# Causal attention and a gated feed-forward block on eight cores: GpSimd issues the low halves' placements after the high halves have landed

## The chip, the cores and the metric

The program runs on the 8 cores of one Trainium2 chip. Every core runs the same program on its own share of the queries; no core waits for another. The metric is the device time in microseconds (us) of the slowest core.

## The reference

The input is x, one sequence of 4096 tokens with 256 channels, in float32. Two layers with a residual follow each other:

```python
x = x + attn(layernorm(x), wq, wk, wv, wo)        # 16 heads of 16 channels, causal, softmax
x = x + ffn(layernorm(x), W_r, W_k, W_v, mu_r, mu_k)

# ffn: each token is mixed with the token before it
x_prev = concatenate([zeros, x[:, :-1]])
xr = mu_r * x + (1 - mu_r) * x_prev
xk = mu_k * x + (1 - mu_k) * x_prev
out = sigmoid(xr @ W_r.T) * (square(relu(xk @ W_k.T)) @ W_v.T)
```

`layernorm` takes mean and variance over the 256 channels (eps 1e-5), and the scores are divided by 4 before the softmax.

## The kernel before, in words

**Shares.** The keys and values of all 4096 tokens are made on every core. The queries are shared: a first piece of 128 tokens (the mini run) and eight bands of 496 tokens each give every core 16 and 8 x 62 queries, each run with the token before it. The 8 main runs are taken two at a time, in four ranges R = 0 to 3. The 16 heads are taken in four groups g = 0 to 3 of four. A pair (R, g) is a unit, 16 in all.

**Chunks.** Keys and values are worked in 8 chunks of 512 tokens, 0 to 7. For each chunk: SyncE loads x (`x_load`, line 524); VectorE takes the statistics (`stats`, line 796); GpSimd raises the variance to the power -1/2 (`rstd`, line 611) and scales the chunk (`scale`, line 624); TensorE transposes it (`xturn`, line 1043) and ScalarE copies it out (line 694); TensorE projects it with the key weights, in two halves of 128 rows (`project`, line 1059); and TensorE makes the values, four blocks of 128 tokens (`value`, line 1079), which ScalarE copies to `values` (line 705). Each head's 16 value channels stand beside a column of ones, so that the product with the probabilities also gives their sum. GpSimd writes the ones of a chunk (`ones`, line 599), and ScalarE's first copy of a chunk's values (block k = 0, line 702) waits for them.

**High and low halves.** Keys and queries are projected in float32 and kept as a float16 high half and a float16 low half, the rest. ScalarE casts the high half out of the bank (line 711), VectorE subtracts it from the bank and so makes the low half (line 864). A score is then high x high + high x low + low x high in one matmul over 48 rows, for which the halves have to lie in three bands of 16 partitions each, twice (once for each of the two heads e of a pair). They are moved there by DMAs inside SBUF, the placements: `put_band` (line 468, its DMA is line 476) moves one band of one chunk, or of the queries ("q"), with two DMAs of 128 KB (144 KB for the queries). Two bands hold the high half and one holds the low half, so a chunk has four high and two low placements. The high ones are issued by SyncE (step `bands`, lines 535 to 541), which waits for ScalarE's cast alone (`hi_ready`); the low ones by GpSimd (lines 626 to 631), which waits for VectorE's subtraction (`lo_ready`). Landings are counted on one semaphore for each part, `high_placed` (4 x 16) and `low_placed` (2 x 16). The last two chunks, 6 and 7, are placed by other code (step `band`, lines 542 and 632), spread out between the maxima.

**Who reads the placements.** TensorE first makes raw scores for the row maxima (`max`, line 1097), which VectorE reduces (line 882). Ahead of its first maximum TensorE waits for the queries' placements, and ahead of the first maximum that reads a chunk it waits for all placements of that chunk, high and low (`wait_bands`, line 479). The maxima of a unit end with a leftover step ("rest") that reads what is left of chunks 0 to 2 in range 0. VectorE then takes the negated maximum (`negmax`, line 889), GpSimd splits it in two float16 parts (lines 652 to 659), TensorE turns these (`turn_max`, line 1110), ScalarE copies them, and SyncE places them as two more rows of the queries (`m_load`, line 561). Scores (line 1003), exponentials (ScalarE, line 739) and the sums over the values (line 1167) follow, and then the output projection and the feed-forward block.

**Order.** All engines walk one list of steps, which `ORDER` (line 192) spells out as a string of letters, one for each of eight streams; each engine does those steps of the list that concern it, in that order, and waits on semaphores for the others. An engine that waits in one step does none of the later ones. Up to the first scores the steps of TensorE that fill a bank share seven PSUM banks in rotation, so each waits until the bank of the seventh step before it has been read.

GpSimd's steps around the change stand in this order: `scale` 4, the low halves of the queries, `ones` 1, the low halves of chunk 2, `ones` 2, `rstd` and `scale` 5, the low halves of chunk 3, `negmax` of unit 0, `ones` 3, `rstd` and `scale` 6, `negmax` of unit 1, the low halves of chunk 4, `ones` 4, `rstd` and `scale` 7, `negmax` of unit 2, the low halves of chunk 5, `negmax` of unit 3.

Of the kernel before, what the change touches and what calls it, by code (L numbers as in the profile page):

```python
# [82 lines left out]
def own_block(i):  # L83

    return 4 * i - 3
# [132 lines left out]
def tokens_of(t):  # L218

    return MC if t == MINI else TQ  # L220


def attention_mix(nc, a):
# [30 lines left out]
    part_of = {which: p for p, which in enumerate(PARTS_OF_KEYS)}  # L254
# [21 lines left out]
    with ExitStack() as ctx:  # L276
# [6 lines left out]
        def sem(name):  # L283
            return ctx.enter_context(nc.semaphore(name))
# [112 lines left out]
        high_placed = [sem(f"high_placed{p}") for p in range(len(PARTS_OF_KEYS))]  # L397
# [47 lines left out]
        def unit(R, g):  # L445

            return GROUPS * R + g
# [50 lines left out]
        def main_parts(slot):  # L498

            return max_parts[:, slot, 0:2].rearrange("p r (e n) -> p e n r", e=2)  # L500

        def mini_parts(slot):

            return max_parts[:, slot, 2].rearrange("p (e n) -> p e n", e=2)
# [65 lines left out]
        @block.gpsimd  # L570
        def _(pool):
            nc.gpsimd.memset(half_minus[:], -0.5).then_inc(ones_ready, 1)
            nc.gpsimd.memset(pow_by[:, 0:2], -0.5).then_inc(ones_ready, 1)
            nc.gpsimd.memset(pow_by[:, 2:4], 0.5).then_inc(ones_ready, 1)
            nc.gpsimd.memset(pow_by[:, 4:5], -0.5).then_inc(ones_ready, 1)
            nc.gpsimd.memset(pow_by[:, 5:6], 0.5).then_inc(ones_ready, 1)
            nc.gpsimd.memset(ones[:], 1.0).then_inc(ones_ready, 1)
            pool.wait_ge(ones_ready, 6)
            for e in range(2):
                pool.dma_start(tri[64 * e:64 * e + RUN], a["tri"]).then_inc(consts_loaded, 16)  # L580
                pool.dma_start(eye_big[64 * e:64 * e + RUN], a["eye_big"]).then_inc(consts_loaded, 16)
            pool.dma_start(eye_h[:], a["eye_h"]).then_inc(consts_loaded, 16)

            for step in plan:
                kind = step[0]
                if step == ("wstat", "wk"):
                    pool.wait_ge(pow_in_ready, 1)
                    nc.gpsimd.tensor_tensor(pow_out[:, 0:4], pow_in[:, 0:4], pow_by[:, 0:4], ALU.pow)\
                        .then_inc(pow_ready, 1)
                elif kind == "beta":  # L590
                    pool.wait_ge(pow_in_ready, 2)
                    nc.gpsimd.tensor_tensor(pow_out[:, 4:6], pow_in[:, 4:6], pow_by[:, 4:6], ALU.pow)\
                        .then_inc(pow_ready, 1)
                elif kind == "ones":

                    j = step[1]
                    pool.wait_ge(work_ready, unit_of["xturn", min(j + 1, NT - 1), NC - 1] + 1)
                    chunk = values[:, TB * VB * j:TB * VB * (j + 1)].rearrange("p (n v) -> p n v", v=VW)
                    last = nc.gpsimd.memset(chunk[:, :, DK:VW], 1.0)
                    if j == NT - 1:  # L600
                        last = nc.gpsimd.memset(values[:, KB * VB:], 1.0)
                    last.then_inc(ones_ready, 1)
                elif kind == "rstd":
                    which = step[1]
                    pool.wait_ge(stats_ready, number["stats", which] + 1)
                    if which == "q":
                        spans = [(P, KB, KB + QT), (RS, KB + QT, KB + QT + 1)]
                    else:
                        spans = [(P, TB * which, TB * (which + 1))]
                    for p, i0, i1 in spans:  # L610
                        last = nc.gpsimd.tensor_tensor(rstd[0:p, i0:i1], var_eps[0:p, i0:i1], half_minus[0:p, 0:i1 - i0],  # L611
                                                       ALU.pow)
                    last.then_inc(rstd_ready, 1)
                elif kind == "scale":
                    which = step[1]
                    pool.wait_ge(rstd_ready, number["rstd", which] + 1)
                    if which == "q":
                        pool.wait_ge(xqp_loaded, 16)
                        tiles = [(P if i < QT else RS, KB + i, xqp[:, i]) for i in range(QT + 1)]
                    else:  # L620
                        pool.wait_ge(x_loaded[which], 16)
                        tiles = [(P, TB * which + k, x_in[:, which, k]) for k in range(TB)]
                    for p, i, src in tiles:
                        last = nc.gpsimd.tensor_scalar(src[0:p], src[0:p], rstd[0:p, i:i + 1], 1.0, ALU.mult, ALU.mult)  # L624
                    last.then_inc(scaled, 1)
                elif kind == "bands":
                    which = step[1]
                    pool.wait_ge(lo_ready, number["project", which, 1] + 1)
                    if which == "q":
                        pool.wait_ge(lo_mini_ready, 1)  # L630
                    put_band(pool, which, 1 if which == "q" else PARTS - 1, True)
                elif kind == "band" and step[2] == PARTS - 1:
                    _, which, band, e = step
                    pool.wait_ge(lo_ready, number["project", which, 1] + 1)
                    pool.wait_ge(max_done, maxima_before[step])
                    put_band(pool, which, band, True, (e,))
                elif kind == "stats2":
                    t = step[1]
                    p = tokens_of(t)
                    pool.wait_ge(var2_ready, number[step] + 1)  # L640
                    nc.gpsimd.tensor_tensor(ve2[0:p, 1, t:t + 1], ve2[0:p, 0, t:t + 1], half_minus[0:p, 0:1], ALU.pow)\
                        .then_inc(rstd2_ready, 1)
                elif kind == "negmax":
                    _, R, g = step
                    slot = unit(R, g) % MAX_SLOTS
                    pool.wait_ge(neg_ready, unit(R, g) + 1)
                    if R:
                        pool.wait_ge(max_turned_ready, unit(R - 1, g) + 1)
                    columns = [main_parts(slot)] + ([mini_parts(slot)] if R == 0 else [])
                    parts, scaled_parts = ([(neg_max[:, slot, n, :, 0:2] if i == 0 else neg_max[:, slot, n, :, 2],  # L650
                                             [to[:, :, m] for m in range(2)]) for i, to in enumerate(columns)] for n in range(2))
                    nc.gpsimd.tensor_scalar(neg_max[:, slot, 1, :, 0:len(runs_of(R))], neg_max[:, slot, 0, :, 0:len(runs_of(R))], 1 / BIG, 1.0, ALU.mult, ALU.mult)\  # L652
                        .then_inc(max_high_ready, 1)
                    for negated, (high, _) in parts:
                        last = nc.gpsimd.tensor_scalar(high, negated, 1 / BIG, 1.0, ALU.mult, ALU.mult)
                    last.then_inc(max_high_ready, 1)
                    pool.wait_ge(max_high_ready, 2 * (unit(R, g) + 1))
                    for scaled_max, (high, low) in scaled_parts:
                        last = nc.gpsimd.tensor_tensor(low, scaled_max, high, ALU.subtract)
                    last.then_inc(max_parts_ready, 1)  # L660
                elif step in masked_through:
                    _, R, g, b, h = step
                    s = number[step]
                    pool.wait_ge(probs_ready, s + 1)
                    for kb, at, first in BLOCKS[R][b]:
                        for n in range(2):
                            if kb == own_block(2 * R + n + 1):
                                at += RC * n - first
                                own = probs[0:RUN, s % PSLOTS, :, at:at + RC]
                                nc.gpsimd.affine_select(own, own, [[0, 2], [1, RC]], ALU.is_ge, 0.0, base=-1, channel_multiplier=-1)\  # L670
                                    .then_inc(probs_masked, 1)
                elif kind == "late_load":
                    pool.wait_ge(v_ready, FREED_CHUNKS * TB)
                    nc.gpsimd.memset(mix_old[:, :, :, 0:1], 0.0).then_inc(old_zero, 1)
# [659 lines left out]
```

## Time and profile before

| what | value |
|---|---|
| time, 3 runs | median 331.83 us (330.65 to 341.85) |
| the profiled execution | 329.26 us; spans of the cores 325.2 to 327.5 us |
| span shown (core 0, the slowest) | 327.5 us |
| TensorE matmuls busy | 305.8 us (93%) |
| VectorE busy | 246.3 us (75%) |
| ScalarE busy | 217.7 us (66%) |
| GpSimd busy | 73.2 us (22%) |
| chain that ended last | TensorE 51%, VectorE 27%, DMA 8%, ScalarE 4%, GpSimd 1% |
| DMA, SyncE's queue / GpSimd's queue | 20.0% / 5.1% of the 16 engines over the span |

Times in the profile are us from the start of core 0's span. PE is TensorE's matmuls, PEld its weight loads, DVE is VectorE, ACT ScalarE, POOL GpSimd, SP SyncE. In a timeline a row has start, length, engine, line, operation, what it writes and reads and how often; square brackets give the engine's idle time before it and what ended it. A DMA's row on an engine is its issue alone; when it lands is told apart.

### The profile page before, as it was taken

What the parts mean: (1) busy time and instruction counts of PE and PEld (TensorE: products, weight loads), DVE (VectorE), ACT (ScalarE), POOL (GpSimd) and SP (SyncE); (2) the same over time, 40 slices, a digit from 0 to 9 for tenths busy, and PEclk for the clock granted to TensorE, in tenths of its full rate; (3) what the DMA queues carried; (4) which work ended last, traced back from release to release, by engine and by line L of the source; (5) the groups of instructions that cost most, each with busy time, mean ns of one, the idle gap of its engine ahead of it and who ended that gap; (6) DMA issues with size and microseconds to landing.
All of it is one profiled execution on the core that took longest, in us unless ns stands there. A gap on an engine that the chain in (4) does not pass through costs nothing.

```text
span 327.5 us, 15200 instructions; the slowest of 8 cores (325.2 to 327.5 us)
## 1 busy us (share of the span) xinstructions
PE 305.8 (93%) x6796; PEld 216.0 (66%) x6796; DVE 246.3 (75%) x538; ACT 217.7 (66%) x317; POOL 73.2 (22%) x213
## 2 busy tenths in 40 slices
PE   8889999499998999999999999999999999999895
PEld 8536666265676676666675677677776677676673
DVE  3797254898977689698988979997998998971022
ACT  1345343043777777574985878878888888889932
POOL 5289434363123121102100202110100102020010
PEclk9999999799999999999999999999999999999999
DMA  6986799866018000001101000000000000000000
GB/s 187 270 198 123 119 175 167 99 101 96 20 49 185 27 5 25 4 2 35 53 4 36 21 26 19 3 4 5 14 11 3 19 6 4 4 2 21 4 2 19
DMA packets 10066, 17.76 MB, mean 54 GB/s; under 512 B 2202, under 2 KB 5226, under 8 KB 9978
## 3 DMA queue, kind: packets, MB, share of 16 engines
q1 hardware_dynamic: 8832, 14.23, 20.0%
q0 software_dynamic: 1024, 2.47, 5.1%
q8 instruction: 54, 0.88, 1.1%
q14 instruction: 12, 0.10, 0.1%
q10 hardware_dynamic: 144, 0.07, 0.1%
HBM read 9.02 MB, written 0.53 MB: 29 GB/s over the span
## 4 chain that ended last, share of the span: by engine, by line
PE 51%; DVE 27%; DMA 8%; issue 6%; ACT 4%; SPq 2%; POOL 1%; POOLq 0%; ACTq 0%; DVEq 0%
DVE row_max L882 20%; PE ctx_ps L1167 14%; PE banks L1097 10%; PE banks L1003 7%; PE banks L1059 5%; PE banks L1079 5%; DMA values<-core_x 5%; DMA early<-core_wv 4%; ACT probs L739 3%; PE banks L1215 3%; DVE bn L796 2%; PE banks L1234 2%; PE banks L1043 1%; PE banks L1110 1%; DVE shared L938 1%
## 5 line engine op out<-in xcount | busy, mean ns | idle before, releaser
L882 DVE TENSOR_REDUCE row_max<-banks 128x1 f32<-128x512 f32 x288 | 179.1, 683 | 23.7 <-PE banks L1097 17.2
L739 ACT ACTIVATE probs<-banks,pow_out 128x1008 f32<-128x1008 f32 (+3 forms) x164 | 161.7, 1036 | 25.9 <-PE banks L1003 24.0
L1097 PE MATMUL banks<-keys,queries 59*64 59x512 f16 (+3 forms) x704 | 91.5, 360 | 7.2 <-DVE row_max L882 5.6
L1167 PE MATMUL ctx_ps<-probs,values 128*32 128x126 f32 (+1 forms) x2656 | 82.1, 264 | 1.3 <-issue 1.3
L1003 PE MATMUL banks<-queries,keys 59*64 59x126 f16 (+1 forms) x2656 | 76.2, 215 | 1.4 <-ACT probs L739 1.4
L1167 PEld LDWEIGHTS ctx_ps<-probs,values 128*32 128x32 f32 x2656 | 62.9, 109 | 14.3 <-issue 10.6
L1003 PEld LDWEIGHTS banks<-queries,keys 59*64 59x64 f16 x2656 | 57.9, 106 | 9.7 <-ACT probs L739 3.5
L1097 PEld LDWEIGHTS banks<-keys,queries 59*64 59x64 f16 x704 | 30.2, 105 | 37.2 <-DVE row_max L882 23.4
L670 POOL TENSOR_SCALAR_AFFINE_SELECT probs<-probs 62x126 f32<-62x126 f32 x64 | 18.8, 294 | 129.0 <-ACT probs L739 128.8
L1079 PE MATMUL banks<-wvT,shared 128*128 128x256 f32 x128 | 33.9, 392 | 0.2 <-DVE row_max L882 0.2
L1059 PE MATMUL banks<-shared,wkT 128*128 128x512 f32 x64 | 31.6, 628 | 1.8 <-ACT shared L694 1.5
L711 ACT CAST halves<-banks 128x512 f16<-128x512 f32 x16 | 9.4, 586 | 31.4 <-PE banks L1059 31.4
L1079 PEld LDWEIGHTS banks<-wvT,shared 128*128 128x128 f32 x128 | 22.5, 190 | 7.6 <-issue 3.8
L705 ACT COPY values<-banks 128x256 f32<-128x256 f32 x32 | 11.9, 375 | 16.4 <-PE banks L1079 12.8
L1059 PEld LDWEIGHTS banks<-shared,wkT 128*128 128x128 f32 x64 | 11.9, 198 | 14.0 <-issue 10.7
L796 DVE BATCH_NORM_STATS2 bn<-values 128x6 f32<-128x256 f32 x32 | 11.2, 410 | 8.6 <-DMA values<-core_x 8.6
L864 DVE TENSOR_TENSOR halves<-banks,halves 128x512 f16<-128x512 f32 x16 | 10.7, 685 | 7.6 <-ACT halves L711 7.6
L652 POOL TENSOR_SCALAR neg_max<-neg_max 128x4 f32<-128x4 f32 (+1 forms) x16 | 3.3, 204 | 56.5 <-DVE neg_max L889 56.5
L611 POOL TENSOR_TENSOR rstd<-var_eps,half_minus 128x4 f32<-128x4 f32 (+1 forms) x10 | 9.8, 980 | 20.2 <-DVE var_eps L856 18.7
L897 DVE RECIPROCAL recip<-banks 126x16 f32<-126x16 f32 (+3 forms) x7 | 1.6, 226 | 16.3 <-PE banks L1183 16.3
L624 POOL TENSOR_SCALAR values<-values,rstd 128x256 f32<-128x256 f32 x28 | 13.0, 483 | 0.7
L476 POOL DMA_DIRECT2D keys<-halves x16 | 8.8, 548 | 17.1 <-DVE row_max L882 9.7
(122 smaller groups left out, 246.7 us busy)
## 6 DMA issues: line engine op xcount, KB each, us to landing
values<-core_x SPq DMA_DIRECT2D x8, 512.0 KB, 14.2
keys<-halves SPq DMA_DIRECT2D x32, 128.0 KB, 4.8
keys<-halves POOLq DMA_DIRECT2D x16, 128.0 KB, 5.2
keys<-core_key_rows SPq DMA_DIRECT2D x16, 88.0 KB
shared<-core_xqp SPq DMA_DIRECT2D x1, 640.0 KB, 9.3
queries<-ctx_sb SPq DMA_DIRECT2D x4, 144.0 KB, 4.9
queries<-max_turned SPq DMA_DIRECT2D x32, 1.0 KB
shared<-core_xq SPq DMA_DIRECT2D x4, 126.0 KB
```

The source lines that it names most:

```text
L624: last = nc.gpsimd.tensor_scalar(src[0:p], src[0:p], rstd[0:p, i:i + 1], 1.0, ALU.mult, ALU.mult)
L670: nc.gpsimd.affine_select(own, own, [[0, 2], [1, RC]], ALU.is_ge, 0.0, base=-1, channel_multiplier=-1)\
L705: nc.scalar.copy(dst, bank[:, 0:D].rearrange("p (h d) -> p h d", d=DK)).then_inc(v_ready, 1)
L739: nc.scalar.activation(probs[:, s % PSLOTS, :, 0:w], scores[:, 2 * (s % 2):2 * (s % 2) + 2, 0:w], ACT.Exp, scale=pow_out[:, 5:6]).then_inc ...
L796: last = nc.vector.bn_stats(bn[0:p, i], src)
L864: nc.vector.tensor_tensor(low[:, oc], bank, high[:, oc], ALU.subtract).then_inc(lo_ready, 1)
L882: nc.vector.reduce_max(row_max[:, slot, e, n, c:c + 1], bank, AXX).then_inc(max_done, 1)
L1003: last = nc.tensor.matmul(out[head_rows(half, 64), e, at:at + TQ - first], keys_of(g, h, e, P * kb + 64 * half, 64), by_run(queries_of(g, ...
L1059: last = nc.tensor.matmul(bank, wT[name][:, c, P * oc:P * (oc + 1)], xqT[:, c, 0:QM] if which == "q" else xT[:, which, c], start=(c == 0), ...
L1079: last = nc.tensor.matmul(bank[:, 0:D], xT[:, j, c, P * k:P * (k + 1)], wT["wv"][:, c], start=(c == 0), stop=(c == NC - 1))
L1097: last = nc.tensor.matmul(bank[head_rows(x, 64), at:at + w], queries_of(g, x, e, slice(RS * r, RS * (r + 1))), keys_of(g, x, e, T * c, w), ...
L1167: last = nc.tensor.matmul(ctx_ps[32 * i:32 * i + 32, first:TQ], values[:, v0:v0 + 32], probs[:, slots[x], e, at:at + TQ - first], start=(k ...
```

## The change

GpSimd's step `bands` gets one more wait. Ahead of the two low placements of a part it now waits until the four high placements of the same part have landed. The step is there for the queries and for chunks 0 to 5, seven times in all. Chunks 6 and 7 are placed by the other code and are as before.

```diff
@@ -628,6 +628,7 @@
                     pool.wait_ge(lo_ready, number["project", which, 1] + 1)
                     if which == "q":
                         pool.wait_ge(lo_mini_ready, 1)
+                    pool.wait_ge(high_placed[part_of[which]], 16 * 4)
                     put_band(pool, which, 1 if which == "q" else PARTS - 1, True)
```

No instruction changes its place on any engine. The first of the two DMAs gets the wait, and all that stands behind it on GpSimd comes after it. GpSimd's stretch from the queries' low halves on (`high_placed0` is the queries' semaphore, `high_placed3` that of chunk 2, and line 599 writes the ones of chunks 1 and 2):

```order
-L476 DMA queries<-early 16x4x1152 [waits lo_mini_ready,lo_ready]
+L476 DMA queries<-early 16x4x1152 [waits high_placed0,lo_mini_ready,lo_ready]
 L476 DMA queries<-early 16x4x1152
 L599 MEMSET values 128x64 [waits work_ready]
-L476 DMA keys<-halves 16x4x1024 [waits lo_ready]
+L476 DMA keys<-halves 16x4x1024 [waits high_placed3,lo_ready]
 L476 DMA keys<-halves 16x4x1024
 L599 MEMSET values 128x64 [waits work_ready]
```

The ones of chunk 1 and of chunk 2 stay behind the low placements and so come behind the new waits too. The stretch of chunk 3 on GpSimd in the changed kernel, whose lines past the change count one more (`high_placed4` is chunk 3's semaphore; the three lines that follow are the negated maxima of unit 0, and line 599 the ones of chunk 3):

```order
L476 DMA keys<-halves 16x4x1024 [waits high_placed4,lo_ready]
L476 DMA keys<-halves 16x4x1024
L653 TENSOR_SCALAR neg_max<-neg_max 128x6 [waits neg_ready]
L656 TENSOR_SCALAR max_parts<-neg_max 128x2x2
L656 TENSOR_SCALAR max_parts<-neg_max 128x2
L660 TENSOR_TENSOR max_parts<-neg_max,max_parts 128x2x2 [waits max_high_ready]
L660 TENSOR_TENSOR max_parts<-neg_max,max_parts 128x2
L599 MEMSET values 128x64 [waits work_ready]
```

Here the maxima that TensorE turns next stand behind the wait; before, the first row waited for `lo_ready` alone.

## Rows read from the trace of the kernel before

**Rows 1.** Busy time of each engine from 85 to 300 us; behind them clock, DMA share, GB/s.

```profile
85.00:300.00 215.00, 207.98 (x5826) 150.10 (x5824) 184.51 (x353) 170.70 (x230) 29.27 (x109) 1.00 0.09 22
```

**Rows 2.** Timeline of TensorE, 45 to 83 us.

```profile
45.31 1.13 PE L1079 MATMUL banks<-wvT,shared 128*128 128x256 f32 x4
46.28 3.92 PE L1059 MATMUL banks<-shared,wkT 128*128 128x512 f32 x8
...
54.20 0.33 PE L1110 MATMUL banks<-eye_h,max_parts 128*4 128x128 f16 x3
...
61.33 0.35 PE L1097 MATMUL banks<-keys,queries 59*64 59x128 f16 x6 [3.86 <-DVE row_max L882]
...
62.52 3.33 PE L1059 MATMUL banks<-shared,wkT 128*128 128x512 f32 x4
...
70.88 3.70 PE L1059 MATMUL banks<-shared,wkT 128*128 128x512 f32 x8
...
82.27 0.33 PE L1110 MATMUL banks<-eye_h,max_parts 128*4 128x128 f16 x3
```

**Rows 3.** Timeline of VectorE, the statistics of chunk 6.

```profile
58.66 1.41 DVE L796 BATCH_NORM_STATS2 bn<-values 128x6 f32<-128x256 f32 x4 [5.77 <-DMA values<-core_x]
```

**Rows 4.** Timeline of GpSimd, 35 to 82 us: low placements and what stands behind them.

```profile
35.42 0.58 POOL L476 DMA_DIRECT2D queries<-early  x1
...
36.76 0.23 POOL L599 MEMSET values<- 128x64 f32 x1
40.99 1.01 POOL L476 DMA_DIRECT2D keys<-halves  x2 [4.01 <-DVE halves L864]
42.88 0.21 POOL L599 MEMSET values<- 128x64 f32 x1 [0.87 <-PE banks L1043]
...
52.04 1.10 POOL L476 DMA_DIRECT2D keys<-halves  x2 [1.40 <-DVE halves L864]
53.17 0.23 POOL L652 TENSOR_SCALAR neg_max<-neg_max 128x6 f32<-128x6 f32 x1
...
67.50 1.12 POOL L476 DMA_DIRECT2D keys<-halves  x2 [0.44 <-DVE halves L864]
68.61 0.23 POOL L599 MEMSET values<- 128x64 f32 x1
...
81.27 0.20 POOL L652 TENSOR_SCALAR neg_max<-neg_max 128x6 f32<-128x6 f32 x1 [3.92 <-DVE neg_max L889]
```

**Rows 5.** SyncE's high placements and their landing: queries, chunks 3, 4, 6 (median alone).

```profile
L476 SPq DMA_DIRECT2D queries<-ctx_sb x4: 547/594/607, 34.5 to 36.4; - x4
...
DMA to landing us min/median/max: 3.5/4.9/7.0
...
L476 SPq DMA_DIRECT2D keys<-halves x4: 553/598/1929, 50.9 to 54.1; - x4
...
DMA to landing us min/median/max: 10.6/12.5/13.1
...
L476 SPq DMA_DIRECT2D keys<-halves x4: 596/602/1857, 66.5 to 68.4; - x4
...
DMA to landing us min/median/max: 3.4/5.6/6.3
...
keys<-halves SPq DMA_DIRECT2D x2, 128.0 KB, 3.1
```

**Rows 6.** Timeline of ScalarE, 37 to 76 us: copies of value blocks, casts of high halves.

```profile
37.67 0.37 ACT L705 COPY values<-banks 128x256 f32<-128x256 f32 x1 [0.28 <-PE banks L1079]
39.39 0.59 ACT L711 CAST halves<-banks 128x512 f16<-128x512 f32 x1 [1.34 <-PE banks L1059]
...
43.72 0.37 ACT L705 COPY values<-banks 128x256 f32<-128x256 f32 x1 [0.23 <-PE banks L1079]
...
70.19 0.37 ACT L705 COPY values<-banks 128x256 f32<-128x256 f32 x1 [0.96 <-PE banks L1079]
...
74.62 0.59 ACT L711 CAST halves<-banks 128x512 f16<-128x512 f32 x1 [1.13 <-PE banks L1059]
```

## Prediction

> **What bounds the kernel now.** I read the spans of the cores first (all eight lie close together, so core 0 stands for them), then the chain of waits, then TensorE's timeline, and last GpSimd's and ScalarE's timelines with the landing times of the placements. The chain runs over TensorE and VectorE nearly all the way. From 85 to 300 us TensorE is busy 207.98 of 215 us [rows 1]: whatever delays it before 85 us is not won back later, since every engine there takes its work from TensorE or hands it work in one fixed order. The change lies in the first 85 us. TensorE's one long pause there is 3.86 us up to 61.33 us [rows 2], and it comes from VectorE, which stands still 5.77 us until chunk 6 of x has landed at 58.66 us [rows 3]. Behind the pause the clock is at its lower level for a while: four projection matmuls take 3.33 us at 62.52 us, eight take 3.70 us at 70.88 us [rows 2].
>
> GpSimd looks idle in the page's busy shares, but it works in order, and small things that others need stand right behind the low placements: the ones columns of a value chunk (36.76, 42.88, 68.61 us) and the negated maxima (53.17, 81.27 us) [rows 4]. So what matters is how long GpSimd is held at each of them.
>
> **How long a burst of high halves takes.** SyncE issues the four of chunk 4 from 66.5 to 68.4 us; they land 3.4 to 6.3 us after their issue, the first at 69.9, the last at 74.7 us [rows 5]. With the two low ones among them that is five more landings in 4.8 us, 0.96 us each. Without the low ones the last lands 1.9 us sooner, at 72.8: 6.3 us after the first issue. The queries' burst (34.5 to 36.4 us, 3.5 to 7.0 us) gives in the same way 43.4 less 2 x 1.08, so 41.2 us, 6.7 us after its first issue [rows 5]. I take 6.3 us for a chunk and 41.2 us for the queries. The upper bound is today's 8.2 us with the low ones in it; the lower one is 1.9 us of issuing and 3.1 us, which a high placement of chunk 6 takes with nothing beside it [rows 5], so 5.0 us. Nothing comes off the other side: no reader waits for the high halves alone.
>
> **The change, wait by wait.** It adds seven waits; the issues themselves and their order stay. Times are those of the profiled execution.
>
> Chunks 0 and 1: GpSimd gets to their low halves about when the high ones land. A wait of a microsecond or two there is swallowed by the next one, and behind it stand only scalings that TensorE uses many microseconds later. I cost them at nothing; without that cover it would be those one or two.
>
> Queries: GpSimd gets there at 35.42 us and now waits until 41.2, 5.8 us. Behind it stand ones 1 (36.76, so 42.6 to 42.8 us) [rows 4] and then ScalarE's first copy of value chunk 1 at 37.67 us, which needs them, and the cast of chunk 2's second half at 39.39 us [rows 6]. Copy (0.37) and cast (0.59) now end at 43.8 instead of 40.0 us: +3.8. With the cast SyncE's high placements of chunk 2 move from 40.0 to 43.8 us, and the loads of chunks 6 and 7 queued behind them.
>
> Chunk 2: the high halves land at 43.8 + 6.3 = 50.1. GpSimd would have issued the low ones at 40.99; it issues them at 50.1, and ones 2 (42.88) ends at 50.1 + 1.0 + 0.2 = 51.3 [rows 4]. ScalarE's copy of value block 2 0 goes from 43.72 [rows 6] to 51.3 and that of 2 1 ends at 52.1. TensorE rotates seven banks, so the sixth maximum and value block 2 2 (45.31 us) need those two banks: 2 2 starts at 52.1 and the projection of chunk 3, 0.97 us later (46.28), at 53.0: +6.8 [rows 2]. The low halves of chunk 2 now travel beside the loads; the first reader, the leftover maximum of unit 0, waits for them perhaps until 64, which the next wait covers.
>
> Chunk 3: the highs, now issued 50.9 to 54.1 us and landing after 10.6 to 13.1 us, the last at 67.2 [rows 5], start 6.8 later, at 57.7. Today's time is that of the two chunk loads in front of them in SyncE's queue, whose bytes have started by about 50 us in both kernels, so I take 66.5 us for the last (bounds: 57.7 + 6.3 = 64.0; with the same 13.1 us after the last issue 57.7 + 3.2 + 13.1 = 74.0). GpSimd issues the lows then, 1.13 us (52.04 to 53.17), and works the negated maxima of unit 0; TensorE turns them 1.03 us after that start (53.17 to 54.20) [rows 2, 4]. So the turn comes at 68.7 instead of 54.20, +14.5. From there to the projection at 62.52 TensorE has 8.32 us less the 3.86 us pause: chunk 6 has long landed, the pause is gone, and the projection starts at 73.2, +10.6. With the pause I take the slow clock to be gone too: 3.33 us less half of 3.70 is 1.5. That leaves +9.1.
>
> Chunk 4: issue 66.5 + 9.1 = 75.6, landed 81.9; the lows take 1.1, ones 4 (68.61) ends at 83.2 [rows 4, 5]. The copy of value block 4 0, which would come at 70.19 + 9.1 = 79.3 [rows 6], ends at 83.6, and the projection of chunk 5, seven banks on, starts then and not at 70.88 + 9.1 = 80.0 [rows 2]: +3.6, together +12.7. (Bounds +2.3 and +5.5.) The maxima of unit 2 stay inside that.
>
> Chunk 5: the cast ends at 74.62 + 0.59 + 12.7 = 87.9 [rows 6], landed 94.2, lows issued 95.3; the negated maxima of unit 3 start then and not at 81.27 + 12.7 = 94.0 [rows 4]. TensorE turns them 1.0 later with nothing in between (82.27) [rows 2]: +1.3 (bounds 0 and +3.2).
>
> **Sum:** 9.1 + 3.6 + 1.3 = +14.0 us on 329.26 us, the profiled execution's own time (span 327.5 and 1.8 around it): 343.3 us. The runs shown lie 1.4 us above it at the lowest and 2.6 at the median; with the 1.4 the forecast is 344.7 us. What can be told from no change is about 2%, 6.6 us: below 325.2 or above 338.5.
>
> **Rivals.** *Short waits, within 2%.* If every burst lands in 5.0 us, chunk 3's too, the cast of chunk 2 ends 2.1 late, project 3 starts 3.7 late, the turn of unit 0 comes at 61.8, and after the pause and the slow clock are taken off +2.3 is left; chunk 4 adds 2.3, chunk 5 nothing: +4.6, 335.3 us. For it: the 3.1 us of chunk 6 [rows 5]. Against it: chunk 4's burst has nothing but its own lows beside it and needs 6.3 us, and chunk 3's highs do stand behind loads. The Trainium skill's page "DMA: Bandwidth & Descriptors" (Anatomy of one DMA) puts a transfer from GpSimd at about 2.0 us and its bytes at 436 GB/s, 2.3 us for 128 KB; if the highs did the same, a burst would take 4.2 us and the sum, by my estimate, come to +1.5. No transfer in these rows lands under 3.1 us, so I give it no chance apart from this rival's.
>
> *Loads in the way, much slower.* The loads of chunks 6 and 7 are issued 3.8 us later, and with them chunk 3's highs may take as long as today after their issue: landed at 74.0, 7.5 us more, 352 us. For it: 10.6 to 13.1 us [rows 5]. Against: the engines start those loads when chunk 2's highs are through, hardly later than today.
>
> *Relief, not slower.* The lows out of the way of the loads: chunk 6 of x, for which VectorE stands still until 58.66 us [rows 3], lands up to 4 x 0.96 = 3.8 us sooner, 326.9 us. This decides only if GpSimd is hardly held, that is, if the queries' highs land by about 37 us instead of 41; the rows have their first landing at 38.0.
>
> *The change does not bite.* Were the highs always down when GpSimd arrives, nothing would change: so it is at chunks 0 and 1, but from the queries on SyncE issues the highs within a few us of GpSimd's lows.
>
> **Chances.** Forecast 0.60 (338.5 to 348), loads in the way 0.20, short waits 0.15, relief or no bite 0.05. Slower: 0.60 + 0.20 + 0.03 of the short waits' upper part = 0.83; same 0.12 + 0.02 = 0.14; faster 0.03. The range from 337 to 352 leaves out most of the last two cases, under 2 in 10.
>
> **What would show it.** Right: GpSimd's idle time before the low placements grows from a few us to over 20, ones 2 ends after 50 us, TensorE pauses before value block 2 2 and before the turn of unit 0, and the stretch from 85 us on keeps its length. Wrong: the queries' highs land by 38 us, or the turn of unit 0 is held by anything but the negated maxima, or TensorE makes up time after 85 us.

## The result and the profile after

The changed kernel takes 355.49 us at the median of four runs (353.83 to 379.44), the kernel before, beside it, 336.84 us (330.65 to 343.78). The ratio is 1.0715, with a 95% interval of 1.0604 to 1.0827. Now and then an execution of any of these kernels has one die at a lower clock and lasts some per cent longer; the medians hold such runs, the ratios do not. The direction was as forecast; the size was not: 355.49 us is 10.8 us over the 344.7 us and outside the range.

The profiled execution took 353.83 us. The spans of its cores are 347.1 to 352.1 us, with a median of 348.6 where the kernel before has 326.3. The rows below are those of core 0, so that they stand beside the rows of before: its span went from 327.5 to 348.1 us, +20.6. From line 632 on, the changed kernel's lines count one more.

TensorE's timeline, core 0 of the changed kernel: start, length, engine, line, operation, tiles, and in brackets the idle time before it and what ended it.

```profile
43.28 2.25 PE L1080 MATMUL banks<-wvT,shared 128*128 128x256 f32 x8 [1.06 <-ACT values L706]
...
52.45 0.63 PE L1098 MATMUL banks<-keys,queries 59*64 59x512 f16 x2 [5.35 <-ACT values L706]
53.07 2.07 PE L1080 MATMUL banks<-wvT,shared 128*128 128x256 f32 x4
54.93 4.99 PE L1060 MATMUL banks<-shared,wkT 128*128 128x512 f32 x8
...
69.51 0.48 PE L1111 MATMUL banks<-eye_h,max_parts 128*4 128x128 f16 x3 [5.64 <-POOL max_parts L660]
...
71.45 3.63 PE L1060 MATMUL banks<-shared,wkT 128*128 128x512 f32 x4
...
75.34 1.98 PE L1060 MATMUL banks<-shared,wkT 128*128 128x512 f32 x4
...
86.78 6.20 PE L1060 MATMUL banks<-shared,wkT 128*128 128x512 f32 x8 [4.36 <-ACT values L706]
...
102.59 0.33 PE L1111 MATMUL banks<-eye_h,max_parts 128*4 128x128 f16 x3 [2.19 <-POOL max_parts L660]
```

Read against [rows 2]. Where before had one long pause in this stretch, there are now three, of 5.35, 5.64 and 4.36 us: ahead of a maximum with value block 2 2 (block 2 of chunk 2) behind it, of the turn of unit 0 and of the projection of chunk 5. Two of them end with ScalarE's copy of a chunk's values and one with GpSimd's split of the negated maxima. Look also at the lengths behind the pauses: the same eight projection matmuls took 3.92 us for chunk 3 before and take 4.99 now; for chunk 5 it was 3.70 and is 6.20. The last turn, of unit 3, has gone from 82.27 to 102.59 us, +20.3: nearly all of the loss has happened by then.

GpSimd's timeline shows who holds these steps:

```profile
41.37 1.10 POOL L476 DMA_DIRECT2D queries<-early  x2 [5.57 <-DMA queries<-ctx_sb]
42.45 0.22 POOL L599 MEMSET values<- 128x64 f32 x1
50.71 1.01 POOL L476 DMA_DIRECT2D keys<-halves  x2 [8.03 <-DMA keys<-halves]
51.71 0.23 POOL L599 MEMSET values<- 128x64 f32 x1
...
67.36 1.10 POOL L476 DMA_DIRECT2D keys<-halves  x2 [12.55 <-DMA keys<-halves]
68.49 0.23 POOL L653 TENSOR_SCALAR neg_max<-neg_max 128x6 f32<-128x6 f32 x1
...
84.83 1.12 POOL L476 DMA_DIRECT2D keys<-halves  x2 [6.20 <-DMA keys<-halves]
85.94 0.23 POOL L599 MEMSET values<- 128x64 f32 x1
...
100.45 1.12 POOL L476 DMA_DIRECT2D keys<-halves  x2 [10.45 <-DMA keys<-halves]
101.59 0.22 POOL L653 TENSOR_SCALAR neg_max<-neg_max 128x6 f32<-128x6 f32 x1
```

Each low placement now stands behind a DMA, and its idle time adds up to 42.8 us over the five (5.57, 8.03, 12.55, 6.20, 10.45). What is late for it is the row below: the ones of chunk 2 come at 51.71 us and not at 42.88, those of chunk 4 at 85.94 and not at 68.61, the negated maxima of unit 0 at 68.49 and not at 53.17 [rows 4]. In ScalarE's timeline the copies wait for exactly these rows:

```profile
52.03 0.65 ACT L706 COPY values<-banks 128x256 f32<-128x256 f32 x2 [6.59 <-POOL values L599]
...
86.26 0.37 ACT L706 COPY values<-banks 128x256 f32<-128x256 f32 x1 [5.57 <-POOL values L599]
```

In [rows 6] the copies of value blocks had waited for TensorE instead. How long the high halves took, from SyncE's issues (the queries', chunk 3's, chunk 4's; count, shortest, median and longest issue in ns, first and last start):

```profile
L476 SPq DMA_DIRECT2D queries<-ctx_sb x4: 547/596/602, 33.9 to 35.8; - x4
...
DMA to landing us min/median/max: 3.5/4.4/5.0
...
L476 SPq DMA_DIRECT2D keys<-halves x4: 552/600/605, 60.6 to 62.5; - x4
...
DMA to landing us min/median/max: 3.3/4.0/4.3
...
L476 SPq DMA_DIRECT2D keys<-halves x4: 588/602/1860, 78.0 to 79.9; - x4
...
DMA to landing us min/median/max: 3.4/4.2/4.6
```

The last issue and the longest landing give 40.8, 66.8 and 84.5 us at the latest. That is 6.9, 6.2 and at most 6.5 us after the first issue of the burst, beside the 6.7 and 6.3 that the prediction took. GpSimd issued at 41.37 and 67.36, so 0.6 us after the landing. The Trainium skill's page "DMA: Bandwidth & Descriptors" (Anatomy of one DMA) fits 2.0 us and 436 GB/s to a transfer from GpSimd; if SyncE's high halves did the same, a burst would take 4.2 us, an estimate from that page. The trace does not agree: none here took less than 6.2.

VectorE's pause of 5.77 us for chunk 6 of x [rows 3] is gone; it comes to these statistics later than the data:

```profile
62.33 1.39 DVE L797 BATCH_NORM_STATS2 bn<-values 128x6 f32<-128x256 f32 x4
```

Last, stretches of core 0: window, length, busy time of TensorE's matmuls, weight loads, VectorE, ScalarE and GpSimd (instructions in brackets), then the granted clock, the DMA share and GB/s:

```profile
40.00:105.00 65.00, 45.50 (x297) 25.21 (x295) 32.77 (x75) 16.02 (x36) 18.08 (x49) 0.84 0.42 81
...
50.90:57.70 6.80, 5.25 (x12) 2.91 (x13) 1.47 (x3) 1.02 (x3) 3.81 (x8) 0.50 0.92 179
68.00:74.80 6.80, 5.29 (x27) 1.99 (x27) 3.68 (x6) 1.00 (x3) 4.30 (x12) 0.50 0.14 40
85.00:91.80 6.80, 5.03 (x6) 2.19 (x7) 1.21 (x3) 0.96 (x2) 4.80 (x13) 0.50 0.14 39
105.00:325.00 220.00, 211.89 (x5963) 153.24 (x5956) 185.35 (x356) 175.27 (x235) 29.25 (x109) 1.00 0.09 23
```

From 105 us on TensorE is as dense as it was [rows 1], at the full clock. The loss lies ahead of that, and the rows in the middle show a part of it that the waits alone do not explain: from late in each of the three pauses on, 6.8 us were run at half the clock (0.50, the 1.2 of its two levels of 1.2 and 2.4 GHz). All eight cores have 0.84 from 40 to 105 us.

### The profile page after: what moved, and what is told of

The parts are those of the page before. It is cut to its first block, busy times and chain, and to the rows that moved or that the text cites. A ratio compares the mean times of both kernels' runs of the same rounds, so it can differ in the third digit from the quotient of the medians.

```text
span 352.1 us, 15206 instructions; the slowest of 8 cores (347.1 to 352.1 us)
## 1 busy us (share of the span) xinstructions
PE 313.3 (89%) x6796; PEld 219.7 (62%) x6796; DVE 246.3 (70%) x538; ACT 216.9 (62%) x317; POOL 73.0 (21%) x213
## 4 chain that ended last, share of the span: by engine, by line
PE 52%; DVE 21%; DMA 8%; issue 7%; ACT 6%; SPq 3%; POOL 3%; POOLq 0%; ACTq 0%; DVEq 0%
DVE row_max L883 17%; PE ctx_ps L1168 13%; PE banks L1098 10%; PE banks L1060 9%; PE banks L1004 7%; DMA keys<-halves 5%; PE banks L1080 4%; PE banks L1216 3%; ACT probs L740 3%; SPq L476 3%; DMA values<-core_x 2%; DMA queries<-ctx_sb 2%; PE banks L1235 2%; PE banks L1044 1%; POOL keys L476 1%
## 5 line engine op out<-in xcount | busy, mean ns | idle before, releaser
L1168 PE MATMUL ctx_ps<-probs,values 128*32 128x126 f32 (+1 forms) x2656 | 83.0, 266 | 2.6 <-issue 2.6
L1060 PE MATMUL banks<-shared,wkT 128*128 128x512 f32 x64 | 35.2, 693 | 6.0 <-ACT values L706 4.4
L1080 PE MATMUL banks<-wvT,shared 128*128 128x256 f32 x128 | 35.5, 405 | 2.1 <-ACT values L706 1.9
L865 DVE TENSOR_TENSOR halves<-banks,halves 128x512 f16<-128x512 f32 x16 | 10.8, 687 | 26.6 <-ACT halves L712 26.6
L1060 PEld LDWEIGHTS banks<-shared,wkT 128*128 128x128 f32 x64 | 13.5, 222 | 20.7 <-issue 18.1
L1111 PE MATMUL banks<-eye_h,max_parts 128*4 128x128 f16 x36 | 4.8, 229 | 8.3 <-POOL max_parts L660 8.2
## 6 DMA issues: line engine op xcount, KB each, us to landing
values<-core_x SPq DMA_DIRECT2D x8, 512.0 KB, 10.6
```

What stands on the lines that cost most here:

```text
L1060: last = nc.tensor.matmul(bank, wT[name][:, c, P * oc:P * (oc + 1)], xqT[:, c, 0:QM] if which == "q" else xT[:, which, c], start=(c == 0), ...
L1080: last = nc.tensor.matmul(bank[:, 0:D], xT[:, j, c, P * k:P * (k + 1)], wT["wv"][:, c], start=(c == 0), stop=(c == NC - 1))
L1168: last = nc.tensor.matmul(ctx_ps[32 * i:32 * i + 32, first:TQ], values[:, v0:v0 + 32], probs[:, slots[x], e, at:at + TQ - first], start=(k ...
```

## The experiments

Theory A, which the profile after suggests: GpSimd's in-order queue is held for a burst of high halves at each step, and what stands behind the wait makes TensorE late; this costs about as much as was worked out, and the slow clock behind three new pauses costs the rest. Rival B: the low halves, issued later, land later, and their readers wait for them. Rival C: the waits push each other, so that all together cost far more than the sum of them apart. "Spans" below are the eight cores' spans of the profiled execution, their median taken against 326.3 us before and 348.6 us after. A single execution is good to a few us in this: the five lowest of the kernel before that ran beside some of the experiments have medians from 322.8 to 328.8 us.

**Hold without delaying the placements.** The wait is put behind the two issues: the low halves leave as soon as they are ready, as before, and GpSimd is held all the same.

```diff
-                    pool.wait_ge(high_placed[part_of[which]], 16 * 4)
                     put_band(pool, which, 1 if which == "q" else PARTS - 1, True)
+                    pool.wait_ge(high_placed[part_of[which]], 16 * 4)
```

> The low placements are issued as early as in the kernel before, and GpSimd waits for the high ones only behind them. Held queue (what costs is the work that stands behind the wait on GpSimd): GpSimd is held as long as with the change or a little longer, since the highs have the lows beside them again (about 8 us for a burst, not 6.3), less the 1.1 us of issuing; 1.06 to 1.09 of the kernel before. Late lows (what costs is that the low halves land later and their readers wait): nothing is late, 0.99 to 1.01.

The first try gives no ratio (median 364.83 us, 363.31 to 366.36), so it was run again.

> The lows issued early and GpSimd held behind them, once more, for an interval. Held queue: 1.07 to 1.085. Late lows: 0.99 to 1.01.

There is no ratio for this one either (median 358.14 us of four runs, lowest 353.91). Its profiled execution took 354.23 us, with spans of 348.8 to 352.5 us, median 351.1: +24.8, no less than the change itself. TensorE's timeline on its core 2:

```profile
52.44 0.63 PE L1098 MATMUL banks<-keys,queries 59*64 59x512 f16 x2 [6.59 <-ACT values L706]
...
70.16 0.48 PE L1111 MATMUL banks<-eye_h,max_parts 128*4 128x128 f16 x3 [6.08 <-POOL max_parts L660]
...
87.66 5.97 PE L1060 MATMUL banks<-shared,wkT 128*128 128x512 f32 x8 [4.71 <-ACT values L706]
...
103.78 0.33 PE L1111 MATMUL banks<-eye_h,max_parts 128*4 128x128 f16 x3 [2.73 <-POOL max_parts L660]
```

The same three pauses stand before the same three steps, although the low halves leave before the high ones have landed. Rival B is out as the cause here: it is the held queue.

**Keep the waits, move the steps out of the way.** The wait and the low placements go behind the small steps that others need (new is a table of the steps behind which they are done; chunks 0 and 1 have no wait any more).

```diff
+LOWS_AFTER = {"q": ("ones", 1), 2: ("ones", 2), 3: ("negmax", 0, 1), 4: ("scale", 7), 5: ("negmax", 0, 3)}
...
-                elif kind == "bands":
+                elif kind == "bands" and step[1] not in LOWS_AFTER:
+                    put_lows(step[1])
...
+                for which, last_step in LOWS_AFTER.items():
+                    if step == last_step:
+                        put_lows(which)
```

> The waits of the queries and of chunks 2 to 5 stay, but each pair of low placements is issued later in GpSimd's order, behind the ones or the negated maxima that used to stand behind it; chunks 0 and 1 have no wait. Held queue: ones 1, ones 2, the negated maxima of unit 0, ones 4 and those of unit 3 come as early as before; left is that the lows of chunk 2 land late beside the loads of x, before the leftover maximum of unit 0 (up to 8 us there, less the pause of 4 us): 1.00 to 1.025. Late lows: as slow as with the change, 1.05 to 1.08.

Measured: 1.026 (1.0125 to 1.0395), a little over what was expected; spans +9.0. Most of the loss is gone, but a new one has come, on core 3:

```profile
53.52 0.65 PE L1105 MATMUL banks<-keys,queries 59*64 59x512 f16 x4 [7.29 <-issue]
```

The first maximum, which waits for all placements of the queries, now stands behind a pause of 7.29 us (7.3 to 7.9 us on all eight cores). The queries' low halves were issued at 44.1 and 44.6 us, beside the loads of x, and took 6.4 and 8.7 us to land, so until 53.3. Here rival B is real. In the changed kernel they are issued at 41.4 and 42.0 us and land after 3.5 and 4.1 us, so by 46.1; the first maximum starts at 46.20 us behind a pause of 0.66 us, and the wait for the ones of chunk 2, which comes right after, covers that. With the same idea for chunks 3 to 5 alone, and no wait for the others:

```diff
+LOWS_AFTER = {3: ("negmax", 0, 1), 4: ("scale", 7), 5: ("negmax", 0, 3)}
```

> The queries and chunks 0 to 2 as in the kernel before; chunks 3 to 5 with the wait, but their low placements issued later in GpSimd's order (behind the negated maxima of unit 1, the scaling of chunk 7 and the negated maxima of unit 3). Held queue: nothing that TensorE needs soon stands behind a wait, 0.99 to 1.005, the lower end if the lows out of the way let chunk 6 of x land sooner. Late lows: chunks 3 to 5 land 3 to 15 us later than before, 1.02 to 1.05.

There is no ratio (median 342.4 us of five runs). The profiled execution took 331.93 us; its spans are 322.9 to 329.9 us, median 324.9: the loss is gone with three of the waits still there. It also shows something that the prediction had as a rival. VectorE's timeline on core 3:

```profile
55.19 1.40 DVE L804 BATCH_NORM_STATS2 bn<-values 128x6 f32<-128x256 f32 x4 [1.56 <-DMA values<-core_x]
```

and that of the same core in the kernel before:

```profile
57.00 1.41 DVE L796 BATCH_NORM_STATS2 bn<-values 128x6 f32<-128x256 f32 x4 [3.98 <-DMA values<-core_x]
```

Chunk 6 of x is there at 55.19 us, 1.8 us sooner; that is also the difference of the medians over the eight cores (55.1 and 56.9). VectorE's pause ahead of it is 1.3 to 1.7 us on all cores and was 3.7 to 5.8. That the low halves of chunk 3, which no longer travel beside this load, are the reason fits, but no run shows it apart from the other moves.

**Some of the waits alone.** Three kernels keep the changed kernel's order and wait only where the list says: ("q", 2), then (3,), then (4, 5).

```diff
-                    pool.wait_ge(high_placed[part_of[which]], 16 * 4)
+                    if which in ("q", 2):
+                        pool.wait_ge(high_placed[part_of[which]], 16 * 4)
```

> Only the waits of the queries and of chunk 2. Held queue with clock: the projection of chunk 3 starts about 8 us late and slow, the pause of 4 us before the kernel's leftover maximum of unit 1 takes up half of it: +5 to +7 us, 1.015 to 1.022. If the first waits set off everything that follows (cascade): nearly the whole loss, 1.05 or more.

> Only the wait of chunk 3. Held queue with clock: the highs of chunk 3 land at 62 to 66 us, the turn of unit 0 comes 10 to 13 us late, the pause of 4 us goes: +6 to +9 us, 1.018 to 1.027. Cascade from the first waits: alone it is hidden in the pause, 1.00 to 1.01.

> Only the waits of chunks 4 and 5. Held queue with clock: the projection of chunk 5 starts 4 us late (6.3 us burst and 0.6 us to wake) and, with the slow clock behind the pause, ends 6.5 us late; the turn of unit 3 adds 2: +8 to +9 us, 1.024 to 1.028. Without the clock: +5 to +6, 1.015 to 1.018. The parts of the three runs together should come near the whole, 1.06 to 1.075, if no wait makes another one longer.

| wait for | ratio (95%) | median span | against before |
|---|---|---|---|
| queries and 2 | none (lowest 335.37 us, median 343.07) | 332.1 us | +5.8 |
| 3 | 1.0364 (1.0193 to 1.0535) | 333.6 us | +7.3 |
| 4 and 5 | 1.0298 (1.0024 to 1.0572) | 334.7 us | +8.4 |
| all | 1.0715 (1.0604 to 1.0827) | 348.6 us | +22.3 |

The three add up to 21.5 us, 0.8 less than all together. Each span is from one execution and good to a few us, so that so close an agreement is partly chance; but rival C needs a sum far under the whole, and the two ratios alone make 6.6% of the 7.2%: rival C is out. The ratio for 3 lies above the 1.018 to 1.027 that was expected, though its interval reaches into it. Each kernel brought the pause that belongs to its waits and a slow clock with it. With those for the queries and 2 the pause is 5.43 us, and the eight matmuls of chunk 3 take 5.27 us (core 0). TensorE's rows on core 0, first with the wait for chunk 3 alone:

```profile
63.76 0.48 PE L1112 MATMUL banks<-eye_h,max_parts 128*4 128x128 f16 x3 [10.24 <-POOL max_parts L661]
...
65.70 3.55 PE L1061 MATMUL banks<-shared,wkT 128*128 128x512 f32 x4
```

and with those for 4 and 5:

```profile
74.84 5.37 PE L1061 MATMUL banks<-shared,wkT 128*128 128x512 f32 x8 [4.61 <-ACT values L707]
...
89.83 0.33 PE L1112 MATMUL banks<-eye_h,max_parts 128*4 128x128 f16 x3 [2.19 <-POOL max_parts L661]
```

Behind the pause of 10.24 us four matmuls take 3.55 us, behind that of 4.61 us eight take 5.37; at the full clock eight take 3.70 [rows 2].

**Fill the pauses.** The changed kernel, with matmuls on constants, whose result nobody reads, ahead of the three steps that come late. They keep TensorE busy in the pauses and leave the waits in place.

```diff
+FILL = {("max", 0, 0, 1, 1, 1): 22, ("turn_max", 0, 0): 23, ("project", 5, 0): 18}
...
+                for _ in range(FILL.get(step, 0)):
+                    nc.tensor.matmul(ctx_ps[:, 0:P], ones[:], ones[:], start=True, stop=True)
```

> The changed kernel with matmuls on constants (22, 23 and 18 of them, into a bank that nobody reads yet) in TensorE's three long pauses: before the sixth maximum, before the turn of unit 0, before the projection of chunk 5. They end before the waits do. Clock (the part of the loss beyond the waits is TensorE's slower clock behind its pauses): the three stretches at the lower clock go or shrink, the eight projection matmuls of chunk 5 take 3.7 us and not 6.2, and 4 to 6 us come back: 1.05 to 1.06. No clock (the rest is longer waits): 1.065 to 1.08.

The first try gives no ratio (median 358.91 us, lowest 346.79). So again:

> The filled kernel once more, for an interval. Clock: 1.045 to 1.06 of the kernel before, 4 to 6 us under the changed kernel, no stretch of 6.8 us at the lower clock between 48 and 95 us. No clock: 1.065 to 1.08.

Measured: 1.0655 (1.0603 to 1.0707), median 349.91 us. That misses what was expected if the clock is the cause (1.045 to 1.06) and lies at the lower edge of what was expected if it is not (1.065 to 1.08); by the ratio alone the clock would not be shown. The windows of its cores decide. First core 0, then core 3, from 40 to 105 us:

```profile
40.00:105.00 65.00, 58.34 (x433) 40.67 (x432) 33.23 (x76) 16.42 (x37) 18.09 (x49) 0.95 0.47 87
...
40.00:105.00 65.00, 59.37 (x651) 42.15 (x649) 39.74 (x88) 22.21 (x46) 19.70 (x55) 1.00 0.43 83
```

and their spans:

```profile
core 0: 347.4 us, clock 0.979
...
core 3: 339.9 us, clock 1.000
```

On five cores the clock still fell for a while (0.95 to 0.97), on core 0 from about 63 to 67 us and on all five between 96 and 108 us; on three (3, 4 and 6) it did not. These three have spans of 339.9, 343.4 and 342.1 us, 6.5 us under the changed kernel's median by the middle one; and the time of the kernel is that of the slowest core, which here is one where it fell. Core 3's timeline of TensorE:

```profile
42.92 2.25 PE L1083 MATMUL banks<-wvT,shared 128*128 128x256 f32 x8 [1.02 <-ACT values L707]
46.69 5.18 PE L1019 MATMUL ctx_ps<-ones 128*128 128x128 f32 x44
...
61.95 5.30 PE L1019 MATMUL ctx_ps<-ones 128*128 128x128 f32 x46
67.18 0.33 PE L1114 MATMUL banks<-eye_h,max_parts 128*4 128x128 f16 x3
...
82.01 3.67 PE L1063 MATMUL banks<-shared,wkT 128*128 128x512 f32 x8 [0.20 <-ACT values L707]
...
95.20 0.33 PE L1114 MATMUL banks<-eye_h,max_parts 128*4 128x128 f16 x3 [2.10 <-POOL max_parts L661]
```

From the first row of value block 2 0 to the turn of unit 3, the stage in what follows, it takes 95.20 - 42.92 = 52.3 us (52.3 on core 1 too). The changed kernel takes 102.59 - 43.28 = 59.3, and the kernel before, whose value block 2 0 starts at 42.65 us, 82.27 - 42.65 = 39.6. So 7.0 us of this stage are the clock's and 12.7 are left for the waits. The 7.0 is a little low: the second fill ends after what TensorE waits for there, GpSimd's split, which core 3 has done at 66.53 us:

```profile
66.18 0.35 POOL L661 TENSOR_TENSOR max_parts<-neg_max,max_parts 128x4 f16<-128x4 f32 x2
```

The turn at 67.18 is thus some 0.6 us later than it need be. These are two cores against each other; the length of the stage on all eight, from value block 2 0 to the turn of unit 3 in the same way, says the same:

| kernel | shortest | median | longest |
|---|---|---|---|
| before | 36.9 us | 38.0 us | 40.0 us |
| changed | 57.9 us | 58.9 us | 59.6 us |
| filled | 52.3 us | 52.7 us | 54.7 us |

By the medians 6.2 us are the clock's and 14.7 the waits'. The one filled core over 52.9 us is core 0, the only one whose clock fell within the stage.

The Trainium skill's page "TensorE: Matmul & The Clock Gate" (HAM oscillation) counts half of the time spent at the lower clock as lost; by that, the 15.6 us for which TensorE was busy in the three stretches (5.25, 5.29 and 5.03) would make an estimate of 7.8. The measured 7.0, or about 7.6 without the late fill, is near it. Over the whole of the three stretches, 20.4 us with the ends of the pauses, the estimate would be 10.2, and the trace does not agree with that.

The changed kernel and the filled one were run once more side by side:

> The changed kernel itself, on the chip of the next run, so that the two can be set side by side. 1.06 to 1.08 of the kernel before, with three stretches of 6.8 us at the lower clock between 48 and 95 us on every core.

> The filled kernel on the chip of the run before. Clock: 4 to 6 us under the changed kernel, at the median of the cores' spans and in the times. No clock: within 1.5 us of it.

Neither has a ratio (medians 362.75 and 360.01 us; the lowest times are 355.94 and 353.65), so their times settle nothing. Their traces do for the stage: it takes 58.1 to 59.7 us on the eight cores of the changed kernel and 52.5 to 55.6 on those of the filled one. In whole times the filled kernel gives back less than was expected (4 to 6 us): 2.3 by the lowest times here, 4.9 by those of the run before it (353.83 and 348.90), 2.0 by the two ratios, whose intervals overlap. The median span of the cores is steadier: 348.6 to 349.9 us in the three lowest executions of the changed kernel, 344.4 to 345.5 us in those of the filled one, so about 4 us.

**The order without the waits.** The order of the kernel that moves chunks 3 to 5 alone, and no wait.

```diff
-                if which in LOWS_AFTER:
-                    pool.wait_ge(high_placed[part_of[which]], 16 * 4)
```

> The order of the run with chunks 3 to 5 placed later, without any wait for the high halves. If the gain of that run is the lows' absence beside the loads of x (order): the same as there, 0.985 to 1.0, chunk 6 of x landing at 55 to 56 us. If it is the wait itself: 0.995 to 1.005, with chunk 6 near 58 us.

Measured: 0.9908 (0.9854 to 0.9962), median 328.62 us of 12 runs beside 333.75 of the kernel before: under 2%, but the interval lies below 1, and it beats both kernels. Its spans are 319.5 to 325.4 us. On core 0 chunk 6 of x is there at 53.14 us, and the clock does not fall:

```profile
53.14 1.41 DVE L802 BATCH_NORM_STATS2 bn<-values 128x6 f32<-128x256 f32 x4 [1.72 <-DMA values<-core_x]
```

By the median of the cores it is there at 55.3 us, beside 56.9 in the kernel before. What is gained here comes from the place of the low halves, not from a wait.

## Why the prediction was right and where it failed

**Right: the place.** GpSimd's idle time grew to 42.8 us where over 20 was named, ones 2 ended after 50 us (51.9), TensorE paused before value block 2 2 and before the turn of unit 0, the latter held by the negated maxima, and the stretch behind kept its length. Holding the queue without delaying the placements costs as much as the change; that is shown.

**Nearly right: the size of the waits.** The steps gave +10.6, +3.6 and +1.3, together 15.5 us before anything was taken off for the clock. Measured by the filled kernel it is 52.3 us of the stage against 39.6 less the 1.5 that the prediction put on the slow clock of before, so 14.2, and 0.6 ahead of the stage: 14.8, or 14.2 without the late fill. That it comes so near is in part luck, as two misses cancel in it. GpSimd issues 0.6 us after the last landing, five times, where nothing was put. The highs of chunk 3 landed 6.2 us after their issue where 8.8 was taken, but SyncE issued them at 60.6 and not at 57.7 us, behind a projection of chunk 3 that started 1.9 us later than forecast (54.93 and not 53.0) and took 4.99 us and not 3.92, so they landed at 66.8, beside the forecast 66.5.

**Wrong: the clock.** The step that failed is the sentence on the projection of chunk 4: with the pause the slow clock was to be gone too, and 1.5 us were taken off. The old pause did go, but the prediction had itself put three new ones in its place and did not price what comes behind them. Step by step on core 0:

| step | predicted | measured | what makes the difference |
|---|---|---|---|
| turn of unit 0 | +14.5 | +15.3 | the waits, with the first slow stretch inside |
| end of the projection of chunk 4 | +9.1 | +11.5 | its first half at the lower clock, 3.63 us beside 1.98 for the second |
| start of the projection of chunk 5 | +12.7 | +15.9 | the above, and 0.8 more at the wait for chunk 4 |
| its end | +12.7 | +18.4 | 6.20 us and not 3.70, the third slow stretch |
| turn of unit 3 | +14.0 | +20.3 | 1.9 at the wait for chunk 5 and not 1.3 |

The clock term should have been +5.5 us (7.0 less the 1.5 of before) and was -1.5. With that the sum is 14.8 + 5.5 = 20.3, which is what core 0 lost; it must come out so, as the filled kernel only divides that loss in two. The experiment in which the pauses are filled shows the 7.0 in the stage; in the time of a whole kernel it is only bounded, from 2.0 to 4.9 us, as on five cores of the filled kernel the clock fell just behind the stage.

**Not in the sum: which core is the slowest.** Of the 10.8 us between forecast and result 6.6 are core 0's (20.6 of span against 14.0). Another 4.0 are those of core 6, whose span is 352.1 us against core 0's 348.1; 1.3 of them are there by the turn of unit 3, at 103.84 us on core 6. Windows of core 6 of the changed kernel, in which the granted clock fell again:

```profile
105.00:130.00 25.00, 22.20 (x641) 17.40 (x640) 18.30 (x34) 17.38 (x29) 6.25 (x24) 0.94 0.33 83
180.00:200.00 20.00, 19.04 (x471) 12.90 (x461) 16.25 (x36) 16.02 (x25) 2.42 (x10) 0.91 0.10 30
```

Why it did there and not on core 0 was not tried and stays open. It does not belong to core 6: in the executions at 354.43 and 356.55 us the slowest are core 3 (352.7 us) and core 1 (354.7). In the kernel before core 0, whose rows the prediction used, was itself the slowest. Nor did it stand for all eight in this stage, although the spans lie close together: its pause of 3.86 us is the longest of any core, cores 1 and 6 have none of 2 us there, and on cores 1, 3 and 7 the clock did not fall at all from 40 to 105 us. By the median of the cores the stage also starts 1.9 us later in the changed kernel (0.6 on core 0); the sum has no term for that, and no run shows what it comes from.

**The rivals.** Short waits fell with the bursts of 6.2 us and more. Loads in the way did not come: chunk 3's highs took 6.2 us, and the result near this rival's 352 us has another cause. Relief is a real mechanism, 1.8 and 1.7 us sooner for chunk 6 by the median of the cores in the two experiments with the moved order of chunks 3 to 5 (the 3.8 us of the rival was its upper end), but under the changed kernel VectorE is later than the load, as the prediction had argued, so it is worth nothing there.

## What to carry to other kernels

A wait put on an engine that works in order costs what stands behind it in the queue; if the issue must wait, move it behind the small steps that others need, and look then for who reads what it brings. When a change makes TensorE pause, price the first matmuls behind every new pause of this length at the lower clock as well: here a third of the loss of core 0 was that, and a term that had it going away was the step that failed. Work out the slowest core's time, not one core's.

## What was not expected of the hardware

- From the last 1.5 to 1.8 us of TensorE's pauses of 5.35, 5.64 and 4.36 us on, three stretches of 6.8 us each had a granted clock of 0.50; after the 3.86 us of the kernel before [rows 2] four matmuls were slow.
- From the last landing of a burst to GpSimd's next issue it took 0.6 us.
- A burst of four high placements with no low ones among them took 6.2 to 6.9 us, and two of GpSimd's beside the loads of x took 6.4 and 8.7 us.
